# The whole shared expert as 32 tiles of the expert stage, and a threshold search with its candidates from one operation

**Profile.** How to read it: one execution, slowest core, us unless ns; L and a number is a source line. 1 busy time by engine, 2 the same in 40 slices (tenths; PEclk the granted TensorE clock), 3 DMA queues, 4 the chain that set the end, 5 groups by cost and what they waited for, 6 DMA issues and landing times. The chain is left out here.

```text
span 1082.4 us, 15090 instructions
## 1 busy us (share of the span) xinstructions
PE 696.8 (64%) x4205; PEld 501.5 (46%) x4205; DVE 594.8 (55%) x1951; ACT 411.5 (38%) x863; POOL 557.4 (51%) x630
## 2 busy tenths in 40 slices
PE   3989999996796678777777008457663354444420
PEld 2456666655475467666666005335442243332210
DVE  1688777775567755555553384569997211111105
ACT  1767777771442234434434003234335432211100
POOL 3241565336344288888878443032210488888870
PEclk9999999997798699999999658866666555555555
DMA  5600333300000133333333700033320133333338
GB/s 144 208 1 2 91 91 91 91 11 20 12 0 1 20 44 41 44 44 43 45 42 44 165 1 1 1 102 88 87 58 15 44 53 51 52 51 52 51 35 233
DMA packets 102677, 61.41 MB, mean 57 GB/s; under 512 B 18976, under 2 KB 97872, under 8 KB 102608
## 3 DMA queue, kind: packets, MB, share of 16 engines
q0 software_dynamic: 24960, 20.24, 13.5%
q1 hardware_dynamic: 73488, 38.24, 12.9%
q10 hardware_dynamic: 4160, 2.10, 0.7%
HBM read 35.35 MB, written 25.20 MB: 56 GB/s over the span
## 5 line engine op out<-in xcount | busy, mean ns | idle before, releaser
L1394 POOL DMA_INDIRECT acc<-ysc,idx x72 | 116.1, 1613 | 30.1 <-issue 21.5
L2226 POOL DMA_INDIRECT acc<-ysc,idx x64 | 101.3, 1583 | 20.0 <-issue 20.0
L2218 POOL DMA_INDIRECT gath<-hx,idx x64 | 62.8, 982 | 57.3 <-SPq L2206 36.9
L665 DVE SCALAR_TENSOR_TENSOR qk<-ps,ex 128x1024 f32<-128x1024 f32 x64 | 78.2, 1222 | 25.6 <-ACT ex L582 25.5
L1387 POOL DMA_INDIRECT gath<-hx,idx x72 | 71.9, 998 | 39.6 <-issue 20.4
L2301 DVE TENSOR_SCALAR ysc<-ps,gath 128x128 f32<-128x128 f32 x64 | 18.0, 345 | 133.6 <-DMA acc<-ysc,idx 123.4
L870 PEld LDWEIGHTS ps<-qk 128*128 128x128 f32 x512 | 63.0, 194 | 54.2 <-issue 43.6
L580 ACT ACTIVATE ex<-ps 128x1024 f32<-128x1024 f32 x64 | 65.6, 1024 | 55.6 <-PE ps L861 55.1
L1431 PE MATMUL ps<-gT,w1t 128*128 128x128 f32 x576 | 83.2, 289 | 4.7 <-issue 0.9
L1474 ACT ACTIVATE hid_e<-ps,b1t 128x128 f32<-128x128 f32 x288 | 81.9, 374 | 0.9 <-PE ps L1431 0.9
L1440 PE MATMUL ps<-w2s,hid_e 128*128 x576 | 81.3, 285 | 0.5 <-ACT hid_e L1474 0.4
(11 more groups left out here) (404 smaller groups left out, 1623.7 us busy)
## 6 DMA issues: line engine op xcount, KB each, us to landing
acc<-zt SPq DMA_DIRECT2D x4, 2112.0 KB, 10.3
accs<-acc SPq DMA_DIRECT2D x16, 512.0 KB, 7.2
hx<-rows SPq DMA_DIRECT2D x8, 384.0 KB, 2.7
gath<-hx,idx POOLq DMA_INDIRECT x136, 2.6
acc<-ysc,idx POOLq DMA_INDIRECT x136, 3.3
x_sb<-in_L_attn_x_dram ACTq DMA_DIRECT2D x4, 512.0 KB, 8.2
w1s<-in_L_ffn_W_dram SPq DMA_DIRECT2D x1, 2048.0 KB, 9.4
hx<-rows SPq DMA_DIRECT2D x8, 256.0 KB, 2.4
```

The costliest lines, as they stand in the source:

```text
L665: eng.scalar_tensor_tensor(qk[:, u // 2 % 2, u % 2, :, :].rearrange("p a n -> p (a n)"), feature_banks(u), 0.0, ex[:, u % 2, :, :].rearran ...
L1394: eng.indirect_dma_start(out=acc0[n % 2], out_offset=bass.IndirectOffsetOnAxis(ap=idx0[:, n:n + 1], axis=0), in_=ysc[:, n % 4, :], in_offs ...
L2218: eng.indirect_dma_start(out=gath[:, (r + 3) % 4, k, :], out_offset=None, in_=hx, in_offset=bass.IndirectOffsetOnAxis(ap=idx[:, e:e + 1], ...
L2226: eng.indirect_dma_start(out=acc[k % 2], out_offset=bass.IndirectOffsetOnAxis(ap=idx[:, e:e + 1], axis=0), in_=ysc[:, r % 2, k, :], in_off ...
```

**Timings so far.**

- median of 3 runs: 1083.71 us (1082.52 to 1089.27)
- the profiled execution: 1084.12 us, span 1082.4 us
- TensorE matmul busy: 696.8 us (64%)
- TensorE weight load busy: 501.5 us (46%)
- VectorE busy: 594.8 us (55%)
- ScalarE busy: 411.5 us (38%)
- GpSimd busy: 557.4 us (51%)
- search rounds: about 281 to 348 us of the span
- expert tiles: about 370 to 600 us of the span
- granted TensorE clock, 285 to 345 us: 1.00
- granted TensorE clock, 345 to 360 us: 0.50
- granted TensorE clock, 405 to 435 us: 0.94

**Computes.**

```python
def _L0_ffn_ref(x, gate_weight, W1, b1, W2, b2, Ws1, bs1, Ws2, bs2):
    ...
    scores = jax.nn.softmax(logits, axis=-1).T
    k = S * CAPACITY                                   # S = 4096, CAPACITY = 2
    vals, idx = jax.lax.top_k(scores.reshape(-1), k)
    ...
    gate = jnp.zeros((Ee, S), x.dtype).at[eidx, tidx].add(vals)
    h = jax.nn.gelu(jnp.einsum('sd,edf->esf', xf, W1) + b1[:, None, :], approximate=True)
    y = jnp.einsum('esf,efd->esd', h, W2) + b2[:, None, :]
    out = jnp.einsum('es,esd->sd', gate, y)
    shared = jax.nn.gelu(xf @ Ws1 + bs1, approximate=True) @ Ws2 + bs2
    out = out + shared
    return out.reshape(Bb, s, Dd)
...
x = x + gb * _L0_ffn_ref(h, ...)
```

**Patch.** The shared expert leaves the search stage. It becomes 32 tiles of 128 tokens among the 72 of the expert stage, spread evenly (after 4 of every 9 tiles): up from h2T, gelu, down, and on VectorE the bias, the gate row and the sum into x_sb, which GpSimd did before on 512 columns at a time. Up and down are now numbered by jobs (104) and not by tiles (72). Search rounds have only the count on TensorE. In the first seven rounds one VectorE operation forms the next candidates from the digits chosen (in float, written as integers); two others that it needs run while TensorE sums. The eighth round forms the threshold by one operation and the next candidates by an OR; the last two keep integer operations.

```diff
-                digit = st2("digit", [P, NCAND], I32)
-                unit = st2("unit", [P, 1])
+                FLOAT_ROUNDS = 8
+                digit = st2("digit", [P, 2, NCAND], I32)
+                weight = st2("weight", [P, NCAND])
+                cur_f = st2("cur_f", [P, 2])
+                after_f = st2("after_f", [P, NCAND])
...
-                        def add_shared(i):
-                            eng.wait_ge(sy_used, i + 3)
-                            fa = facc[:, i % 2, :, :]
-                            step(eng.tensor_tensor(fa, fa, bs2[:, None, :].to_broadcast([P, 4, D]), ALU.add))
-                            step(eng.tensor_tensor(fa, fa, grow[:, i // CPB, 1:2, :].to_broadcast([P, 4, D]), ALU.mult))
-                            xs = x_sb[:, i * 4:i * 4 + 4, :]
-                            eng.tensor_tensor(xs, xs, fa, ALU.add).then_inc(sh_added, 1)
-
-                        for i in range(NC):
-                            add_shared(i)
...
-                        def keep_y(i):
-                            eng.wait_ge(sy_ps, i + 3)
-                            if i > 1:
-                                eng.wait_ge(sh_added, i - 1)
-                            eng.activation(facc[:, i % 2, :, :].rearrange("p k d -> p (k d)"), bank(4 + i % 2),
-                                           ACT.Copy).then_inc(sy_used, 1)
-
-                        for i in range(NC):
-                            for k in range(FK):
-                                eng.wait_ge(sh1_ps, i * FK + k + 1)
-                                if k == 0:
-                                    eng.wait_ge(sy_ps, i + 1)
-                                col = E0 * FK + k
-                                eng.activation(hid[:, i % 2, k, :], bank(k), ACT.Gelu_apprx_tanh,
-                                               bias=b1c[:, col:col + 1]).then_inc(shid_ready, 1)
-                            if i > 0:
-                                keep_y(i - 1)
-                        keep_y(NC - 1)
...
                         def search(k):
+                            unit = 1 << (BITS - (k + 1) * DB)
                             for m in range(NCAND):
                                 last = eng.tensor_scalar(hit[:, m, :], sflat[:, :], cand[:, m:m + 1].bitcast(F32), 0.0,
                                                          ALU.is_ge, ALU.add, accum_out=cnt[:, m:m + 1])
                             last.then_inc(cnt_ready, 1)
-                            step(eng.tensor_scalar(digit[:, :], digit[:, :], DB, None, ALU.logical_shift_right))
+                            now, then = cur_f[:, k % 2:k % 2 + 1], cur_f[:, 1 - k % 2:2 - k % 2]
+                            if 0 < k < FLOAT_ROUNDS - 1:
+                                step(eng.scalar_tensor_tensor(now, chosen[:, :], float(unit << DB), then, ALU.mult, ALU.add))
+                                step(eng.scalar_tensor_tensor(after_f[:, :], weight[:, :], float(unit >> DB),
+                                                              now.to_broadcast([P, NCAND]), ALU.mult, ALU.add))
+                            elif k == FLOAT_ROUNDS - 1:
+                                step(eng.scalar_tensor_tensor(now, chosen[:, :], float(unit << DB), then, ALU.mult, ALU.add))
                             eng.wait_ge(cnt_ps, k + 1)
                             step(eng.tensor_scalar(enough[:, :], ps[:, 7, 0:NCAND], float(CAP0), 0.0, ALU.is_ge, ALU.add,
                                                    accum_out=chosen[:, :]))
-                            step(eng.tensor_scalar(inc[:, :], chosen[:, :], unit[:, :], None, ALU.mult))
-                            eng.tensor_scalar(unit[:, :], unit[:, :], 1.0 / (1 << DB), None, ALU.mult)
-                            step(eng.tensor_tensor(cur[:, :], cur[:, :], inc[:, :], ALU.bitwise_or))
-                            step(eng.tensor_tensor(cand[:, :], cur[:, 0:1].to_broadcast([P, NCAND]), digit[:, :],
-                                                   ALU.bitwise_or))
-
-                        step.straight()
+                            if k < FLOAT_ROUNDS - 1:
+                                step(eng.scalar_tensor_tensor(cand[:, :], chosen[:, 0:1].to_broadcast([P, NCAND]),
+                                                              float(unit), after_f[:, :], ALU.mult, ALU.add))
+                            elif k == FLOAT_ROUNDS - 1:
+                                step(eng.scalar_tensor_tensor(cur[:, :], chosen[:, :], float(unit), now, ALU.mult, ALU.add))
+                            else:
+                                step(eng.tensor_scalar(inc[:, :], chosen[:, :], float(unit), None, ALU.mult))
+                                step(eng.tensor_tensor(cur[:, :], cur[:, :], inc[:, :], ALU.bitwise_or))
+                            if FLOAT_ROUNDS - 1 <= k < ROUNDS_T - 1:
+                                step(eng.tensor_tensor(cand[:, :], cur[:, 0:1].to_broadcast([P, NCAND]),
+                                                       digit[:, k + 1 - FLOAT_ROUNDS, :], ALU.bitwise_or))
...
-                        def up(i):
-                            for k in range(FK):
-                                eng.wait_ge(shid_ready, (i - 1) * FK + k + 2)
-                                eng.matmul(bank(k), w1s[:, E0, k * P:(k + 1) * P], h2T[:, ds(i * CHUNK, CHUNK)],
-                                           start=True, stop=True).then_inc(sh1_ps, 1)
-
-                        def down(i, u):
-                            eng.wait_ge(shid_ready, (i + 1) * FK + 1)
-                            eng.wait_ge(sy_used, i + 1)
-                            for c in range(4):
-                                for k in range(FK):
-                                    last = eng.matmul(bank(4 + u)[:, c * P:(c + 1) * P],
-                                                      hid[:, u, k, c * P:(c + 1) * P], w2s[:, E0, k, :],
-                                                      start=(k == 0), stop=(k == FK - 1))
-                            last.then_inc(sy_ps, 1)
-
-                        def body(i, u, prev, nxt):
-                            count(i)
-                            if nxt:
-                                up(i + 1)
-                            down(i, u)
-
-                        eng.sem_inc(sy_ps, 2)
-                        eng.sem_inc(sy_used, 2)
-                        for k in range(FK):
-                            eng.matmul(bank(k), w1s[:, E0, k * P:(k + 1) * P], h2T[:, 0:CHUNK],
-                                       start=True, stop=True).then_inc(sh1_ps, 1)
-                        chunks(eng, body)
-                        for k in range(NC, ROUNDS_T):
+                        for k in range(ROUNDS_T):
...
+                SHARED = NT - 4 * NS
+
+                def shared_past(n):
+                    return (n + 1) * SHARED // NTL
+
+                def job(n):
+                    return n + shared_past(n - 1)
+
+                def shared_job(n):
+                    return shared_past(n) > shared_past(n - 1)
...
-                            after(eng, fs_ready, m - RING + 1)
+                            if m >= RING:
+                                eng.wait_ge(f_done, job(m - RING) + 1)
                             eng.indirect_dma_start(out=gath[:, m % RING, :], out_offset=None, in_=hx0,
                                                    in_offset=bass.IndirectOffsetOnAxis(ap=idx0[:, m:m + 1], axis=0)
                                                    ).then_inc(f_gathered[m % RING], 16)
 
                         def scatter(n):
-                            eng.wait_ge(fs_ready, n + 1)
+                            eng.wait_ge(f_done, job(n) + 1)
...
-                        def up(n):
+                        def up(q, n):
                             eng.wait_ge(fT_ready, n + 1)
                             eng.wait_ge(fb_ready, n + 1)
-                            after(eng, fh_ready, n - 1)
+                            after(eng, fh_ready, q - 1)
                             for k in range(FK):
-                                last = eng.matmul(bank(1 + n % 2)[:, k * P:(k + 1) * P],
+                                last = eng.matmul(bank(1 + q % 2)[:, k * P:(k + 1) * P],
                                                   w1t[:, n % 3, k * P:(k + 1) * P],
                                                   gT[:, n % 2, :], start=True, stop=True)
                             last.then_inc(fu_ps, 1)
 
-                        def down(n, e):
-                            eng.wait_ge(fh_ready, n + 1)
-                            after(eng, fy_read, n - 1)
+                        def up_shared(q, j):
+                            after(eng, fh_ready, q - 1)
                             for k in range(FK):
-                                last = eng.matmul(ps[:, 3 + n % 2, 0:D], hid[:, n % 2, k, :],
-                                                  w2s[:, ds(e, 1), k, :].rearrange("p a d -> p (a d)"),
```

(131 more changed lines are left out.)

**Effect.** Run time went down by 2.4%.

The kernel after took 1058.74 us (median of 4 runs, 1057.21 to 1059.58); run beside it, the kernel before took 1083.71 us (1082.52 to 1089.27; one more execution of it took 1276.73 us and is left out here, and with it the median is 1086.49 us). The ratio, of the means without that one, is 0.9755, with a 95% interval of 0.9712 to 0.9798, so it is 2.45% faster. Its profiled execution took 1059.09 us, with a span of 1057.3 us, 25.1 us under that of before.

What follows compares the result with a forecast made beforehand. It took VectorE's chain to bound the search and TensorE, just over GpSimd, the expert stage. From 1083.7 us, less 25 for the search, plus 15 for the expert stage, it forecast 1074 us, 8 times in 10 between 1063 and 1089.

Steps and rivals of the forecast that it cites:

- The search: Ten search rounds: without shared work beside them and with shorter candidates, they fall from 67.0 to 42 us, giving back 25 us.
- the chain: Search rounds: VectorE's seven counts, TensorE's sum and small operations set the pace; the count's matmul queues behind the shared expert's.
- The expert stage: Stage of 72 tiles: with 32 shared jobs added, it grows by 15 us over GpSimd's 230 us.
- TensorE becomes the pace setter: Expert stage: TensorE's tiles and jobs make 235 us, just over GpSimd's 230 us, so TensorE sets the pace.
- 175 us of its own for 72 tiles: Expert stage: TensorE's own need for the tiles, its 55 us of waits for gathered rows taken off GpSimd's 230 us.
- 60 us for 32 jobs: Expert stage: the shared expert's jobs of 16 passes cost TensorE 1.87 us each, 60 us in all.
- The 10 us for coupling: Expert stage: 10 us added for waits between engines, with two nearly level, more VectorE work per job and queues in order.
- The case against: Expert stage: hand-overs don't overlap, job 2.3 us atop tile's 2.7; 38 us more, kernel 1097 us; slower by over 1%: 0.11.
- The clock: Search: should not matter much; the count's 0.69 us wait in the last round already stood in a stretch granted 0.5.

**Why the prediction missed: the search was sized right, the expert stage was not.**

The prediction said 1074 us, 9.7 us less than before; the kernel took 1058.74 us, 25.0 us less, outside the range of 1063 to 1089 us. It had the direction, and it missed in one of two terms.

**The search: predicted to give back 25 us, gave 25.8 us.** The ten rounds went from 67.0 to 41.2 us. The prediction read the price of a round without shared work from the last round of the kernel before (4.6 us) and took 0.5 us off for the shorter candidates; the trace has 4.08 us. The reading of why rounds were slow was only half right. It called VectorE the chain, with TensorE's sum queued. In the rounds that also held the shared expert's up and down for a chunk of 512 tokens, TensorE alone set the pace: sum, up (3.5 us) and down (3.6 us) without a gap, 7.23 us a round. With the new candidates alone, beside the shared expert, the round stayed at 7.23 us and the kernel gained only 2.9 us (1080.52 against 1083.43 us). With the move alone, and the old candidate operations, it took 1064.20 us, 19.5 us less than the kernel before. Most of the gain comes from taking the chunks out of the rounds, and the candidates are worth 5.5 us only after that.

**The expert stage: predicted to grow by 15 us, grew by 2.6 us. This is the step that failed.** The prediction said that TensorE becomes the pace setter: 175 us of its own for 72 tiles, 60 us for 32 jobs, and 10 us for waits between engines that are nearly level, 245 us against GpSimd's 230 us. The runs show that GpSimd stayed the pace setter: in 180 us of the kernel after, its work and the 0.30 us of issue ahead of each transfer fill 179.5 us. With the scatters left out, which takes 1.9 us of every 3.19 us off GpSimd and leaves TensorE its work, TensorE did the same tiles and jobs in 214.3 us in place of 230.1 us, from the first tile's up to the last one's; so it had 16 us to spare in the kernel after. Three terms were off:

- The tiles alone took 167.1 us with the scatters and the jobs both left out, 169 us when scaled from 71 steps to 72 tiles, and not 175 us. The prediction took TensorE's waits for gathered rows (54.6 us) off the stage and called the rest TensorE's need. But the rest holds idle time as well: weight loads were busy for only 117.78 of 180 us there (65%), and waits by which the profile names no one ("issue") are part of the rest. Even the 167.1 us hold 7.2 us in which TensorE's matmuls waited for VectorE's copy of a tile's bias.
- The jobs add 47 us and not 60 us. The passes of a job took 1.88 us where they were read, as predicted from the shared expert's passes, but by its code a job has no tile to wait for and no expert to look up, and it closes gaps beside it; on the path it costs 1.47 us. The waits on issue ahead of the tiles' up matmuls fell from 14.7 to 6.6 us with the jobs, 0.25 us a job, and the matmuls' waits for VectorE's copy of the bias, which are part of these gaps, from 7.2 us in 14 tiles to 0.5 us in one. What makes the rest of the difference was not measured by itself.
- The 10 us for coupling were argued from "two engines nearly level", and never came: all that the stage grew by is 2.6 us. The engines were not level, with 214 us of need under a pace of 71 x 3.19 = 226 us. That gathers issued 4 tiles ahead took up the uneven steps is likely, but no run varied it.

**The main cause of the outcome.** The shared expert moved from a stage where its TensorE work was on the path to one where TensorE waited 55 us for gathered rows, and there it is nearly free. The move alone brought 19.5 us of the 25 us, by shorter search rounds (45.7 us in place of 67.0 us for ten), and the candidates the rest. With the shared expert left out altogether the kernel takes 1057.91 us, 0.8 us less than with it, and the expert stage of its trace is 3.2 us shorter. GpSimd issues a tile's gather and scatter every 3.19 us before and after, 112 transfers in 180 us both times.

The Trainium skill says, in "Perfetto Trace Analysis", Identifying the Most-Contended Engine, that the busy share of matmuls is not a good measure of how close TensorE is to its limit, and points to that of weight loads (and to the arithmetic done) in its place. The traces agree in part. In 180 us of the expert stage of before, matmuls were busy 138.66 us (77%) and weight loads 117.78 us (65%), and 25 jobs still fitted in. By an estimate from the traces (985 passes at 0.89 us for 8) the passes end to end are 110 us, 61%, nearer the loads' share. But neither share tells what the stage can take: the tiles alone took 167.1 us of the 226.3 us from first to last up in the kernel before, 74%. Without scatters the loads stood at 95%.

**The other side.** The case against (hand-overs that don't overlap, so that a tile and a job take 2.7 and 2.3 us and the stage 38 us more) didn't occur; no row was given for its 2.7 us a tile, and the prediction's own 175 us are 2.4 us. ScalarE and VectorE got the new work and stayed at 100.81 and 113.20 busy us of 180.

**The clock** played no part in the miss: it was granted 0.98 in these 180 us before and 0.99 after. In the search after it stood at 0.50, with TensorE busy for 6.97 of 45 us, where it was 1.00 from 285 to 345 us before; a round of 4.08 us has VectorE's seven counts of 0.40 us in it, and the sum's wait there (0.69 us where no helper runs beside it) is that which the last round of before already showed at 0.50.

**What to carry to other kernels.**

When work is moved to a stage that another engine paces, price it against the receiving engine's measured need and not against its waits of one kind: lighten the pace setter (here, leave out the scatters) and read how fast the rest runs. Work that runs beside a chain of short hand-overs is not free if it holds an engine of the chain for longer than the chain's own wait; find a stage whose pace comes from something else, such as the issue of transfers. And shorten the chain only after the work beside it is gone: the same edit was worth 2.9 us before the move and 5.5 us after it (2.1 and 4.5 us in the rounds themselves).

**What the runs showed of the hardware.**

The issue of indirect transfers is a pace of its own. A gather of 128 rows took GpSimd 0.99 us and an adding scatter 1.59 us, with 0.30 us ahead of each, in the kernels before and after and with the shared expert left out (a gather took 0.94 us with the scatters left out); the 16 DMA engines were busy for only a third of the stage (share 0.33).

A tiny VectorE operation can wait for a GpSimd one that has nothing to do with it. In the kernel before, around one count:

```profile
300.93 1.26 POOL L1147 TENSOR_TENSOR facc<-facc,bs 128x512 f32<-128x512 f32 x1 [3.25 <-ACT facc L1166]
300.99 1.22 DVE L1227 TENSOR_TENSOR cur<-cur,inc 128x1 int32<-128x1 int32 x1
```

The OR of one column takes 0.15 us alone (348.04 us in the same trace) and 1.22 us here, and both operations end together. It is so in seven rounds. The Trainium skill, in "SBUF — State Buffer", section "SBUF: two separate sides", states that GpSimd and a VectorE operation with two inputs in SBUF take a shared pair of ports as an exclusive lock, whichever starts first (for two inputs, only against a GpSimd operation that reads SBUF); this trace agrees, with 1.22 against 0.15 us. It cost little in the kernel before, as TensorE set the pace of six of those rounds; in the seventh, where no up follows, it was on the path. With the shared expert's sums on VectorE the search has no such row.
